# Scan stage: rings, leads and load order changed

### Which function is being tuned?

```python
# layer 0, per picture; 384 inner channels, 16 states n
def step(hc, inp):
    d_t, B_t, C_t, u_t_ = inp
    dA = jnp.exp(d_t[..., None] * A)                                  # "decay"
    hc = dA * hc + (d_t * u_t_)[..., None] * B_t[:, None, :]          # "inflow"
    y_t = jnp.einsum('bdn,bn->bd', hc, C_t)                           # "outflow", summed over n
    return (hc, y_t)
...
y = ys.transpose(1, 0, 2) + u_c * Dskip
...
# layer 1, per picture and head
attn = jnp.einsum('bhdn,bhdm->bhnm', q, k) * temperature[None]
attn = jax.nn.softmax(attn, axis=-1)
out = jnp.einsum('bhnm,bhdm->bhdn', attn, v)
```

### What does the change do?

B and C rows get rings of their own, of 3 slots each: a B slot is free after GpSimd's inflow products of its state, a C slot after VectorE's outflow products. The ring of inflow products has 6 slots instead of 4. The pair sum of 1536 columns becomes three of 512, each placed behind one inflow product, and the product du = delta * u of 1024 columns becomes two of 512. The store of a finished chunk of y stands two states later in the sync queue. The first loads of attention move from ScalarE's queue to the sync queue and are interleaved with the first loads of the scan; attention's values get a semaphore of their own, which TensorE waits for ahead of the second matrix product instead of ahead of the scores.

```diff
         self.s_ps = ph.ps("s", [128, s_bufs, TC])
         self.o_ps = ph.ps("o", [128, o_bufs, BANK])
         self.loaded = [ph.sem(f"attn_in{i}") for i in range(2)]
+        self.v_in = ph.sem("v_in")
         self.k_in = [ph.sem(f"k_in{i}") for i in range(KT // QTR)]
         self.ones, self.s_ready, self.p_ready = ph.sem("v_ones"), ph.sem("s_ready"), ph.sem("p_ready")
         self.pv_done, self.o_ready = ph.sem("pv_done"), ph.sem("o_ready")
...
 
     def need(self, i):
 
-        return sum(16 * (3 if self.new_head(j) else 2) for j in range(i % 2, i + 1, 2))
+        return 32 * (i // 2 + 1)
 
     def load_keys(self, sp, i, part):
 
...
             sp.dma_start(self.k[half * 64:(half + 1) * 64, :, cols], self.dk[self.units[i][0], :, :, cols]
                          ).then_inc(self.k_in[part], 16)
 
-    def load(self, sp, i):
+    def load_queries(self, sp, i):
         rows, col, kv, qb = self.unit(i)
         h, sem = self.units[i][0], self.loaded[i % 2]
         if i >= 2:
...
         for half in range(2):
             sp.dma_start(self.q[half * 64:(half + 1) * 64, qb, :, :], self.dq[h, :, :, ds(col + half * BANK, BANK)]
                          ).then_inc(sem, 16)
+
+    def load_values(self, sp, i):
+        kv = self.unit(i)[2]
+        sp.dma_start(self.v[:, kv, :, 0:HD], self.dv[self.units[i][0]]).then_inc(self.v_in, 16)
+
+    def load(self, sp, i):
+        self.load_queries(sp, i)
         if i == 0:
             for part in range(KT // QTR):
                 self.load_keys(sp, i, part)
         if self.new_head(i):
-            sp.dma_start(self.v[:, kv, :, 0:HD], self.dv[h]).then_inc(sem, 16)
+            self.load_values(sp, i)
 
     def store(self, sp, i):
         rows, col, _, _ = self.unit(i)
...
         kv = self.unit(i)[2]
         if g == 0:
             pe.wait_ge(self.ones, 1)
+        if t == 0 and self.new_head(i):
+            pe.wait_ge(self.v_in, 16 * (self.order.index(self.units[i][0]) + 1))
         pe.wait_ge(self.p_ready, g + 1)
         if t == 0 and i >= self.o_bufs:
             pe.wait_ge(self.o_ready, i - self.o_bufs + 1)
...
         STATES = NST * NTC
         ALL = STATES * PER
         NG, NU, LAG = att.steps, len(units), 8
-        BCS, HBANKS, DBUS, HCS = 3, 3, 4, 5
+        BCS, HBANKS, DBUS, HCS = 3, 3, 6, 5
         first = lambda a: a % 4 == 0
         second = lambda a: a % 4 == 1
         lands = lambda a: sum(not first(i) for i in range(a + 1))
         sums = lambda a: sum(first(i) for i in range(a + 1))
         chunk_in = [[ph.sem(f"chunk_in{i}_{m}") for m in range(DB)] for i in range(2)]
         y_stored = [ph.sem(f"y_stored{i}") for i in range(2)]
-        bc_in = [ph.sem(f"bc_in{i}") for i in range(BCS)]
+        b_in = [ph.sem(f"b_in{i}") for i in range(BCS)]
+        c_in = [ph.sem(f"c_in{i}") for i in range(BCS)]
         du_done, y_init, da_ready = ph.sem("du_done"), ph.sem("y_init"), ph.sem("da_ready")
         dbu_ready, h_ready, hc_ready = ph.sem("dbu_ready"), ph.sem("h_ready"), ph.sem("hc_ready")
         added, paired = keep["added"], ph.sem("paired")
...
             delta = ph.sb("delta", [128, 2, DB, TC])
             du = ph.sb("du", [128, 2, DB, TC])
             y = ph.sb("y", [128, 2, PIECES, DB, BANK])
-            bc = ph.sb("bc", [128, BCS, 2, TC])
+            b_row = ph.sb("b_row", [128, BCS, TC])
+            c_row = ph.sb("c_row", [128, BCS, TC])
             dbu = ph.sb("dbu", [128, DBUS, BANK])
             hc = ph.sb("hc", [128, HCS, DB, BANK])
             h = ph.ps("h", [128, HBANKS, BANK])
...
             sp.dma_start(delta[:, j % 2, m, :], token("delta", j)[:, m, :]).then_inc(chunk_in[j % 2][m], 16)
             sp.dma_start(du[:, j % 2, m, :], token("u", j)[:, m, :]).then_inc(chunk_in[j % 2][m], 16)
 
-        def load_bc(sp, a):
+        def row(i, a):
+            j, n = divmod(a, NST)
+            src = dram["bc"][i * NST + n:i * NST + n + 1, j * TC:(j + 1) * TC]
+            return src.partition_broadcast(128).rearrange("p a l -> p (a l)")
+
+        def load_b(sp, a):
+            if a >= BCS:
+                sp.wait_ge(dbu_ready, (a - BCS + 1) * PER)
+            sp.dma_start(b_row[:, a % BCS, :], row(0, a)).then_inc(b_in[a % BCS], 16)
+
+        def load_c(sp, a):
             if a >= BCS:
                 sp.wait_ge(hc_ready, (a - BCS + 1) * PER)
-            j, n = divmod(a, NST)
-            for i in range(2):
-                src = dram["bc"][i * NST + n:i * NST + n + 1, j * TC:(j + 1) * TC]
-                sp.dma_start(bc[:, a % BCS, i, :], src.partition_broadcast(128).rearrange("p a l -> p (a l)")
-                             ).then_inc(bc_in[a % BCS], 16)
+            sp.dma_start(c_row[:, a % BCS, :], row(1, a)).then_inc(c_in[a % BCS], 16)
 
         def store_y(sp, j):
             for half in range(PIECES):
...
 
                 if scan:
                     load_chunk(sp, 0, 0)
-                    load_bc(sp, 0)
-                    for m in range(1, DB):
-                        load_chunk(sp, 0, m)
+                    load_b(sp, 0)
+                    if NU:
+                        att.load_queries(sp, 0)
+                        att.load_keys(sp, 0, 0)
+                    load_chunk(sp, 0, 1)
+                    load_c(sp, 0)
+                    load_chunk(sp, 0, 2)
+                    if NU:
+                        att.load_values(sp, 0)
+                        att.load_keys(sp, 0, 1)
+                    load_b(sp, 1)
+                    load_c(sp, 1)
+                    load_b(sp, 2)
+                    if NU:
+                        for part in range(2, KT // QTR):
+                            att.load_keys(sp, 0, part)
+                        att.load(sp, 1)
                     for a in range(1, STATES):
-                        load_bc(sp, a)
+                        if a >= 2:
+                            load_c(sp, a)
+                        if a + 1 < STATES and a + 1 >= BCS:
+                            load_b(sp, a + 1)
                         if a in keys_at:
                             att.load_keys(sp, *keys_at[a])
                         if a in swap_at:
...
                         if a % NST == 4 and a // NST + 1 < NTC:
                             for m in range(DB):
                                 load_chunk(sp, a // NST + 1, m)
-                        if a % NST == BCS + 2 and a >= NST:
+                        if a % NST == BCS + 4 and a >= NST:
                             store_y(sp, a // NST - 1)
                     store_y(sp, NTC - 1)
                 else:
+                    for i in range(min(2, NU)):
+                        att.load(sp, i)
                     for i in range(NU):
                         swap_units(i)
                         if i + 1 < NU and att.new_head(i + 1):
...
                                    scale=keep["a"][:, m, n:n + 1]).then_inc(da_ready, 1)
 
                 ahead = HBANKS if NU else ALL
-                for i in range(min(2, NU)):
-                    att.load(act, i)
                 if scan:
                     for q in range(ahead):
                         decay(q)
...
 
             @block.gpsimd
             def _(pool):
-                def start_block(j, m):
-
-                    i = DB * j + m
-                    pool.wait_ge(y_init, i + 1)
-                    pool.tensor_tensor(du[:, j % 2, m, :], delta[:, j % 2, m, :], du[:, j % 2, m, :],
+                def start_block(j, m, half):
+
+                    cols = slice(half * BANK, (half + 1) * BANK)
+                    pool.wait_ge(chunk_in[j % 2][m], 32 * (j // 2 + 1))
+                    pool.wait_ge(y_init, DB * j + m + 1)
+                    pool.tensor_tensor(du[:, j % 2, m, cols], delta[:, j % 2, m, cols], du[:, j % 2, m, cols],
                                        ALU.mult).then_inc(du_done, 1)
 
                 def inflow(q):
                     j, n, m, a, cols = place(q)
+                    if n == 0:
+                        half = cols.start // BANK
+                        pool.wait_ge(du_done, PER * j + (DB * half + m if j == 0 else PIECES * m + half) + 1)
                     if cols.start == 0:
-                        if n == 0:
-                            pool.wait_ge(du_done, DB * j + m + 1)
-                        pool.wait_ge(bc_in[a % BCS], 32 * (a // BCS + 1))
+                        pool.wait_ge(b_in[a % BCS], 16 * (a // BCS + 1))
                     if q >= DBUS:
                         pool.wait_ge(h_ready, q - DBUS + 1)
-                    pool.tensor_tensor(dbu[:, q % DBUS, :], du[:, j % 2, m, cols], bc[:, a % BCS, 0, cols],
+                    pool.tensor_tensor(dbu[:, q % DBUS, :], du[:, j % 2, m, cols], b_row[:, a % BCS, cols],
                                        ALU.mult).then_inc(dbu_ready, 1)
 
-                def finish_unit(u):
+                def add_to_pair(q):
+
+                    _, _, m, a, _ = place(q)
+                    u = q // DB
+                    if second(a):
```

(40 more changed lines are left out.)

### Where does the old version spend its time?

One profiled execution on the slowest core, in us unless ns is written; L12 is line 12 of the kernel. 1 busy time (PEld: TensorE's weight loads), 2 busy tenths in 40 slices (PEclk: granted clock), 3 DMA queues, 4 the chain that ended last, 5 costly groups with the idle time before them and its releaser, 6 DMA issues. The chain is left out here.

```text
span 7547.4 us, 75077 instructions
## 1 busy us (share of the span) xinstructions
PE 5206.2 (69%) x24604; PEld 1726.8 (23%) x24604; DVE 5228.6 (69%) x6448; ACT 4165.9 (55%) x4708; POOL 2808.3 (37%) x2160
## 2 busy tenths in 40 slices
PE   7000005565898769775888769775888769789997
PEld 3000002321222213321222113321222113323332
DVE  6798988965888778765888778666888778700001
ACT  4333311135898725246888725246888625267774
POOL 0688930004788700004888600005788600000000
PEclk8555557677999888777999888777999888799998
DMA  2688761326988833436988832427888833411112
GB/s 100 189 205 211 192 171 28 101 104 174 225 205 209 223 104 77 125 106 183 222 207 208 224 106 66 136 101 187 218 209 207 209 105 77 125 42 34 32 33 73
DMA packets 382131, 1085.71 MB, mean 144 GB/s; under 512 B 122349, under 2 KB 149433, under 8 KB 362393
## 3 DMA queue, kind: packets, MB, share of 16 engines
q1 hardware_dynamic: 294128, 717.67, 32.6%
q0 software_dynamic: 55296, 302.01, 19.9%
q10 hardware_dynamic: 32296, 61.05, 2.7%
HBM read 574.14 MB, written 204.47 MB: 103 GB/s over the span
## 5 line engine op out<-in xcount | busy, mean ns | idle before, releaser
L923 DVE TENSOR_TENSOR_SCAN mix_ps_h<-mix_ps_h,mix_carry,mix_dbu 128x512 f32<-128x512 f32 x1536 | 1970.8, 1283 | 573.0 <-POOL mix_dbu L872 236.6
L674 ACT ACTIVATE mix_p<-mix_ps_s,keep_temp 128x1024 f32<-128x1024 f32 x1760 | 2110.3, 1201 | 354.3 <-PE mix_ps_o L646 176.9
L872 POOL TENSOR_TENSOR mix_dbu<-mix_du,mix_bc 128x512 f32<-128x512 f32 x1536 | 2072.1, 1604 | 327.7 <-DMA mix_bc<-scratch_bc 171.2
L632 PE MATMUL mix_ps_s<-mix_q,mix_k 64*128 64x512 f16 x10560 | 1398.8, 387 | 512.7 <-DMA mix_v<-scratch_v 273.7
L646 PE MATMUL mix_ps_o<-mix_p,mix_v 128*64 128x512 f32 x7040 | 1742.8, 617 | 0.1
L838 ACT ACTIVATE mix_ps_h<-mix_delta,keep_a 128x512 f32<-128x512 f32 x1536 | 1064.0, 693 | 689.2 <-DVE mix_hc L942 681.0
L942 DVE TENSOR_TENSOR mix_hc<-mix_ps_h,mix_bc 128x512 f32<-128x512 f32 x1536 | 1034.9, 674 | 0.0
L1044 PE MATMUL l0post_ps_ps<-l0post_acc,keep_w_out 128*96 128x512 f32 x384 | 194.1, 645 | 1059.1 <-DVE l0post_acc L1093 1059.1
L1446 DVE SCALAR_TENSOR_TENSOR l1pre_qkv<-l1pre_pad,keep_dw,l1pre_qkv 96x2048 f32<-96x2048 f32 x384 | 880.6, 2339 | 3.7
L632 PEld LDWEIGHTS mix_ps_s<-mix_q,mix_k 64*128 64x128 f16 x10560 | 408.0, 95 | 1787.3 <-ACT mix_p L674 642.5
L616 POOL MEMSET mix_v<- 128x960 f32 x4 | 3.6, 898 | 2118.4 <-POOLq L59 2118.4
(11 more groups left out here) (163 smaller groups left out, 4538.3 us busy)
## 6 DMA issues: line engine op xcount, KB each, us to landing
mix_y<-mix_hc POOLq DMA_DIRECT2D x384, 768.0 KB, 10.1
mix_bc<-scratch_bc SPq DMA_DIRECT2D x512, 512.0 KB, 7.1
mix_k<-scratch_k SPq DMA_DIRECT2D x96, 384.0 KB, 12.5
scratch_u<-l0pre_u_conv SPq DMA_DIRECT2D x12, 2048.0 KB, 6.3
scratch_z<-l0pre_z_silu ACTq DMA_DIRECT2D x12, 2048.0 KB, 6.3
mix_delta<-scratch_delta SPq DMA_DIRECT2D x48, 512.0 KB, 12.4
mix_du<-scratch_u SPq DMA_DIRECT2D x48, 512.0 KB, 13.8
scratch_y<-mix_y SPq DMA_DIRECT2D x32, 768.0 KB, 19.9
```

The source lines that it names most:

```text
L632: mm = pe.matmul(self.s_ps[:, g % self.s_bufs, cols], self.k[rows, n, t * 128:(t + 1) * 128], self.q[rows, qb, n, :], start=(n == 0), stop ...
L674: act.activation(self.p[:, g % 3, :], self.s_ps[:, g % self.s_bufs, :], ACT.Exp, bias=self.keep["temp"][:, 1, h:h + 1], scale=self.keep["t ...
L872: pool.tensor_tensor(dbu[:, q % DBUS, :], du[:, j % 2, m, cols], bc[:, a % BCS, 0, cols], ALU.mult).then_inc(dbu_ready, 1)
L923: dve.tensor_tensor_scan(h[:, q % HBANKS, :], h[:, q % HBANKS, :], dbu[:, q % DBUS, :], carry[:, col:col + 1], ALU.mult, ALU.add).then_inc ...
```

### How long did it take before?

| what | value |
|---|---|
| median of three runs | 7546.62 us (7543.93 to 7546.97) |
| the profiled execution's own time | 7549.32 us |
| its span in the profile | 7547.4 us |
| VectorE busy | 5228.6 us (69%) |
| TensorE matmuls busy | 5206.2 us (69%) |
| ScalarE busy | 4165.9 us (55%) |
| GpSimd busy | 2808.3 us (37%) |
| scans (L923), 1536 of them | 1970.8 us busy, 1283 ns each |
| inflow products (L872), 1536 | 2072.1 us busy, 1604 ns each |
| outflow products (L942), 1536 | 1034.9 us busy, 674 ns each |
| exponentials of attention (L674), 1760 | 2110.3 us busy, 1201 ns each |
| pair sums (L882), 128 | 464.9 us busy, 3632 ns each |

### Faster or slower?

Run time went down by 3.5%.

The changed kernel takes 7281.07 us, the median of four runs (7261.33 to 7293.48), against 7545.27 us of before in the same comparison: a ratio of 0.9651, with a 95% interval of 0.9636 to 0.9667. That is 264 us less. The profiled execution took 7275.87 us, its span is 7274.1 us.

What follows compares the result with a forecast made beforehand. VectorE's 570 us of idle time before the scans was taken as the most to win; 60 + 120 + 30 = 210 us, less about 15 us, gave 195 us and a forecast of 7350 us, between 7250 and 7470 us.

Steps and rivals of the forecast that it cites:

- the steady stretch: Scan stages after the pass starts: 40 us of 109 us idle won per attention pass, 120 us, plus 30 us without attention.
- The bound: Scan stages: VectorE's 570 us of idle time before the scans is the most the change can win.
- The start of the attention passes: Attention loads on the sync queue: first scan some 30 us earlier, 20 us counted for the shared queue, 60 us for three passes.
- The values: Attention passes: TensorE's 20 us wait for the values moves behind the first scores, worth a few us each time.
- Rings, lead and spread: Steady stretch: B slot returned after GpSimd's use, GpSimd six pieces ahead, pair sums and du not in one block; unweighted.
- The 15 us for smaller instructions: Taken off the 210 us sum: about 15 us for smaller GpSimd instructions and stalls that only move to the next waiter.
- C as the row that stays late: Scan stages: C still returns only after VectorE's product, so a late C stops VectorE as before; no size given.
- The other side: Attention passes: one load queue delays first data some 20 us, again at chunk changes; about 7590 us; chance of slower 0.08.

### Why was the prediction right, and which term was too small?

The forecast was 7350 us, between 7250 and 7470 us; measured were 7281.07 us. Direction, range and mechanism held. The gain was 264 us where 195 us were forecast.

The main cause of the outcome is that VectorE no longer runs dry in the scan stages: its idle time there fell by 282 us, from 573 us ahead of the scans to 256 us ahead of the scans and 36 us ahead of the outflow products. Two groups of edits made it, and one kernel splits them. With B and C tied together again (the rings), four product slots instead of six (the lead), and pair sums and du in one block each (the spread), the kernel took 7426.90 us. So these three, all about when GpSimd is late, hold 146 us. The other 118 us come from what stays in that kernel: attention's first loads on the sync queue among the scan's, the values' own semaphore, and the later store of y, which showed nothing in the pass without attention. Set against the sum of the forecast, the start and the values gave 58 us more than the 60 us counted, the steady stretch 4 us less than the 150 us, and the 15 us taken off were not needed: 195 + 58 - 4 + 15 = 264 us.

- *The bound.* The prediction took VectorE's 570 us of idle time as the most that could be won, and nothing else. Right: VectorE's busy time stayed at 5228 us and half of the idle time went.

- *The start of the attention passes.* The prediction expected the first scan some 30 us earlier and counted 20 us of it, 60 us for three passes. This term, with the values' wait beside it, was the one too small. (The 22.2 us that it gave to ScalarE's last issue are two issues, the first of 21.47 us; the sum does not use them.) The first scan came 35 us earlier in each pass (about 45 us to about 10 us). The deduction for data that are not there yet was right in kind: the first five scans take 18 us or more instead of 11 us, which takes back 7 to 9 us a pass, close to the 10 counted. How much too small depends on what stands beside it: putting these loads back on ScalarE's queue alone cost 60 us (7340.91 us), just what was counted; with rings, lead and spread undone, load order, semaphore and store gained 118 us over before. The 58 us between were not split by a run.

- *The values.* The prediction gave "a few us each time" to TensorE's later wait for them. With rings, lead and spread undone, about 34 us in three passes are left that neither the start nor these three explain; that they are the values' was not shown. In the changed kernel TensorE waits 32.2 us for the values instead of 273.7 us, but now 99.4 us for the keys and 50.2 us for the queries (no row and 9.3 us before), so a good part of the wait only moved.

- *Rings, lead and spread.* The prediction put 150 us on the steady stretch and took off 15 us for dearer GpSimd instructions. With the three undone together 146 us went, so the size of the sum is right, partly by luck: the pass without attention won 50 us where 30 us were counted, and the share of the other three passes that hangs on these edits is 112 us by the start times of the scans, where 120 us were counted. Undone one by one the three cost 50 us (B tied to C), 74 us (four slots) and 41 us (blocks), 165 us in all and thus a little more than together: beside attention the losses overlap, so the single costs must not be added. In the pass without attention it is the other way round: undoing rings and lead together costs 21.7 us of the 50 us won, the blocks alone cost 1.2 us (that pass takes 737.7 us instead of 736.5 us), and all three together cost the whole. There the spread and the other two cover for each other. The prediction named all three without weights; the lead showed most, though its distance from the rings is little above the noise.

- *The 15 us for smaller instructions.* GpSimd's whole busy time rose by 34 us (2808.3 to 2842.5 us). Nothing of that shows in the time: the pass without attention takes 737.7 us with the large blocks put back alone and 736.5 us with the small ones. This deduction was not needed.

- *C as the row that stays late.* The prediction said that a late C row would stop VectorE as before, since a C slot comes free only after VectorE's product. Right, and small: 27 us in three waits of 8.1 to 10.5 us.

- *The other side.* The prediction's strongest counter-case was that with all loads in one queue, attention passes get their first values and second-state rows 20 us later and lose that again at the chunk changes, for 7590 us. The queue does make the first scans of a pass slower, by 7 to 9 us. It loses nothing later: where the next chunk's loads stand in the queue, at the sixth state of a chunk, VectorE's waits of 77.7 us over all passes became 0.6 us, and with B tied to C again they are 57 us. So it is B's own ring, with B issued a state ahead, that prevents the loss which the counter-case expected there.

### What carries over to other kernels?

When four engines feed each other in a fixed order and none is full, look for the places where the waits repeat (here: the sixth state of a chunk, one state of every four, the first scan of a pass) and ask which ring's owner frees a slot late, rather than which engine is busiest. Two operands with different readers belong in rings of their own (50 us here), and the lead has to cover the longest block that the producer does between two products; six products covered blocks of 3.6 us in the pass without attention, and did not beside attention, so try it in the stage that counts. An early start is worth its own time less what the stage then waits for the data behind it, so undo such an edit alone before it is credited in full.

### What did the runs show of the hardware?

- *Issuing a load can hold an engine for long.* Before the change ScalarE stood 22.23 us in the last two issues of queries (21.47 us in the first of them), behind the keys and values in its queue, and 40 us in all before its first work of the stage; on the sync queue two key loads behind the values took 12.04 us to issue (11.34 us the first). Most issues around them took 0.3 to 1.2 us. The traces do not say what a long issue waits for. The Trainium skill, "DMA: Bandwidth & Descriptors", section "Issuing engines are not separate DMA queues", says that starting transfers from several engines saves only the sequencer's time, "which is usually small relative to the DMA itself". The trace differs in size at this place: ScalarE's loads of queries landed 7.8 us after their issue (median of 16), less than the 22.23 us that two issues took, and with all these loads on the sync queue, among the scan's, VectorE's first scan came 35 us earlier in each attention pass.

- *Doing the pair sums in thirds made GpSimd's records longer, not its work.* A third took 1559 ns, a whole one 3632 ns; three thirds are 1.29 times the whole. Records of neighbouring instructions overlap, though: in the changed kernel a third, a product and the next third start 1.22 us apart (269.27, 270.49 and 271.71 us) where each is recorded with about 1.55 us. By these starts three thirds take 3.66 us, as much as the whole one, and the sum of GpSimd's groups is more than the time it was busy.
